# The last residual as a unit-matrix product in PSUM, with a new order of work on all engines

**Profile.** How to read it: one execution, slowest core, us unless ns; L and a number is a source line. 1 busy time by engine, 2 the same in 40 slices (tenths; PEclk the granted TensorE clock), 3 DMA queues, 4 the chain that set the end, 5 groups by cost and what they waited for, 6 DMA issues and landing times.

```text
span 3360.8 us, 56669 instructions
## 1 busy us (share of the span) xinstructions
PE 2990.8 (89%) x19904; PEld 1769.7 (53%) x19904; DVE 3044.2 (91%) x4381; ACT 2186.5 (65%) x4145; POOL 1751.5 (52%) x996
## 2 busy tenths in 40 slices
PE   3489999999999999999999999999999999999887
PEld 1145555555555555555555555555555555555555
DVE  2889999999999999999999999999999999999872
ACT  2457666766666666766676776666677666676542
POOL 1545556554556555455655555655555565555530
PEclk8689999999999999999999999999999999999777
DMA  3434444334444333444433344442344443334400
GB/s 120 125 76 123 105 120 123 85 87 97 123 102 123 104 85 82 120 105 120 123 91 82 95 123 102 123 108 83 82 118 111 114 123 99 83 86 108 97 4 8
DMA packets 206963, 335.11 MB, mean 100 GB/s; under 512 B 35836, under 2 KB 185436, under 8 KB 202588
## 3 DMA queue, kind: packets, MB, share of 16 engines
q1 hardware_dynamic: 202928, 329.17, 38.7%
q10 hardware_dynamic: 3756, 2.33, 0.2%
HBM read 268.38 MB, written 62.99 MB: 99 GB/s over the span
## 4 chain that ended last, share of the span: by engine, by line
PE 40%; DVE 32%; ACT 16%; issue 10%; POOL 1%; DMA 1%; ACTq 0%; SPq 0%; DVEq 0%; POOLq 0%
DVE u L877 13%; DVE u L870 9%; DVE mpad L991 7%; PE PS L1180 6%; PE PS L1093 5%; PE PS L1190 4%; ACT region L789 4%; PE PS L1049 3%; ACT PS L642 2%; PE PS L1162 2%; PE PS L1198 2%; PE PS L1083 2%; ACT cv L696 2%; PE PS L1076 2%; ACT h L743 1%
## 5 line engine op out<-in xcount | busy, mean ns | idle before, releaser
L556 POOL TENSOR_TENSOR u<-dtxr,Bb 128x788 f32<-128x788 f32 x768 | 1327.7, 1731 | 1331.8 <-DVE u L870 736.3
L877 DVE TENSOR_TENSOR_SCAN u<-PS,u 128x394 f32<-128x394 f32 x1536 | 1454.2, 963 | 86.2 <-ACT PS L642 73.0
L642 ACT ACTIVATE PS<-dtr,negA 128x392 f32<-128x392 f32 x1536 | 901.1, 592 | 559.2 <-DVE u L877 546.5
L870 DVE TENSOR_TENSOR u<-u,Cb 128x788 f32<-128x788 f32 x768 | 796.7, 1037 | 2.1 <-DMA Cb<-scr 2.1
L789 ACT ACTIVATE region<-PS 99x788 f32<-99x788 f32 x384 | 311.5, 834 | 180.2 <-PE PS L1180 178.9
L1162 PE MATMUL PS<-kh,q 32*99 32x197 f32 x3072 | 345.5, 356 | 90.6 <-DVE mpad L991 43.5
L991 DVE TENSOR_REDUCE mpad<-PS 99x4 f32<-99x788 f32 x384 | 364.2, 963 | 27.9 <-PE PS L1162 25.1
L1162 PEld LDWEIGHTS PS<-kh,q 32*99 32x99 f32 x3072 | 228.8, 165 | 273.3 <-DVE mpad L991 141.6
L1049 PE MATMUL PS<-u,sumR 128*32 128x394 f32 x3072 | 343.7, 520 | 21.9 <-DVE u L870 20.5
L1180 PE MATMUL PS<-q,kh 32*99 32x197 f32 x3072 | 289.6, 382 | 8.7 <-ACT region L789 2.6
L1180 PEld LDWEIGHTS PS<-q,kh 32*99 32x99 f32 x3072 | 197.0, 179 | 118.2 <-ACT region L789 51.9
(11 more groups left out here) (133 smaller groups left out, 4350.9 us busy)
## 6 DMA issues: line engine op xcount, KB each, us to landing
dtr<-dts SPq DMA_DIRECT2D x384, 197.0 KB, 4.9
dtxr<-dxs SPq DMA_DIRECT2D x384, 197.0 KB, 5.1
region<-in_x_dram SPq DMA_DIRECT2D x32, 1176.0 KB, 5.3
Bb<-scr SPq DMA_DIRECT2D x512, 49.2 KB, 4.8
Cb<-scr SPq DMA_DIRECT2D x512, 49.2 KB, 4.5
dts<-dt SPq DMA_DIRECT2D x32, 591.0 KB, 3.0
dxs<-dtx SPq DMA_DIRECT2D x32, 591.0 KB, 3.8
hdump<-hT SPq DMA_DIRECT2D x32, 394.0 KB, 5.4
```

The source lines that it names most:

```text
L556: TT(u[k % NU][:], dtxr[:, g:g + 2, :], Bb[:, m:m + 1, :].to_broadcast([128, 2, T]), ALU.mult).then_inc(input_term, u_done.step(k))
L642: A(images(PS[:, EB + i, 0:T])[:, :, 1:], images(dtr[:, SR * c + h + i, :])[:, :, 1:], ACT.Exp, scale=negA[:, c, h + i, m:m + 1]).then_inc ...
L870: TT(u[k % NU][:], u[k % NU][:], Cb[:, m:m + 1, :].to_broadcast([128, 2, T]), ALU.mult).then_inc(c_applied, hc_done.step(k))
L877: V.tensor_tensor_scan(u[k % NU][:, i, :], PS[:, EB + i, 0:T], u[k % NU][:, i, :], 0.0, ALU.mult, ALU.add).then_inc(scanned, h_done.step(( ...
```

**Old kernel.**

| what | before |
|---|---|
| time, median of 3 runs | 3361.42 us (3356.67 to 3367.79) |
| the profiled execution's own time | 3362.56 us |
| its span | 3360.8 us |
| PE busy | 2990.8 us (89%) |
| DVE busy | 3044.2 us (91%) |
| ACT busy | 2186.5 us (65%) |
| POOL busy | 1751.5 us (52%) |
| chain of waits, by engine | PE 40%, DVE 32%, ACT 16%, issue 10% |

**Task.**

```python
h = patch_embed(x)                                   # (64, 197, 192)
h = layernorm(h + mamba(h, w_in, w_conv, w_xproj, w_dt, b_dt, a_log, d_param, w_out))
qkv = h @ W_qkv.T + b_qkv + top2_lora(h)             # 8 experts, rank 16
attn = softmax(q @ k.T * scale)                      # 12 heads of 16
h = layernorm(h + (attn @ v) @ W_proj.T + b_proj)    # the tail: residual, statistics, last pass
```

**Change tried.** The residual of the tail goes to TensorE: after the three products of the projection, a fourth one with the unit matrix adds `h1` into the same PSUM tile. The addition on DVE is gone. The statistics on DVE and the last pass on ACT read PSUM, and the banks `proj0` and `proj1` are free once the last pass has read them, where they were free after the addition. All four tables are new.

```diff
 PE_PLAN = {
-    1: ["f xz1", "a out0", "f xz2"], 2: ["a out1", "f xz3", "f xz4"], 3: ["a h1T", "a gate"],
-    4: ["z proj0", "f xz5", "z proj1"], 5: ["a spread", "a q0", "a q1"], 7: ["f bc"], 8: ["a q2"],
-    9: ["a k0", "a k1"], 10: ["a s0", "a k2", "a v0", "a s2"], 11: ["a s1"], 12: ["a s4"],
-    13: ["a s5", "a s6", "e patch0"], 14: ["a s3", "a s8"], 15: ["a s9", "a v1"],
-    16: ["a s7", "e patch1", "a s10", "e xz0", "a s11"], 17: ["a m", "a t2"],
-    18: ["a t1", "a t0", "a t3", "a pv0", "a t4", "a t5", "a pv1"], 19: ["a t6", "a t7"],
-    20: ["a pv2", "a t8", "a t9", "a pv3"], 21: ["a t10", "a t11"], 22: ["a pv4"], 23: ["a pv5", "a r"],
+    0: ["f xz1"], 1: ["a out0", "f xz2"], 2: ["a out1", "f xz3"], 3: ["f xz4", "a h1T"],
+    4: ["f xz5", "a gate", "z proj0", "f bc"], 5: ["z proj1", "a spread"], 7: ["a k1"],
+    8: ["a v0", "a q2", "a k0"], 9: ["a k2", "a q0"], 10: ["a q1", "e patch0", "a s0", "a s1"],
+    11: ["a s2", "a s5", "a s4"], 12: ["a s3"], 13: ["a v1", "a s9", "a s6"], 14: ["a s11", "e patch1"],
+    15: ["a s8", "a s7", "a s10"], 16: ["e xz0", "a m"], 17: ["a t2", "a t1", "a t0", "a t3", "a pv0"],
+    18: ["a t4", "a t5", "a pv1"], 19: ["a t7", "a t6", "a pv2"], 20: ["a t9", "a t8"], 21: ["a pv3"],
+    22: ["a t11", "a t10", "a pv4"], 23: ["a pv5", "a r"],
 }
 ACT_PLAN = {
-    0: ["f xz1"], 2.5: ["f xz2"], 3: ["f xz3"], 3.5: ["a dev"], 4: ["a h1T"], 5: ["a gate", "f xz4"],
-    5.5: ["f xz5"], 6: ["a wr"], 6.5: ["f silu"], 7: ["z dev", "a q0"], 7.5: ["f bc"], 8.5: ["a q2"],
-    9.5: ["z fin"], 10: ["a k0", "a k1", "a q1"], 12: ["a k2"], 12.5: ["a v0"], 13: ["f abs", "f ep"],
-    13.5: ["f square"], 15.5: ["f lp"], 16: ["f large"], 16.5: ["f relu", "a v1"], 17.5: ["a e2", "a e1"],
...
+    0: ["f xz1"], 1.5: ["f xz2"], 2.5: ["f xz3", "a dev"], 3: ["f xz4"], 3.5: ["a h1T", "f xz5"],
+    4.5: ["f silu"], 5: ["a gate", "a wr"], 6: ["f bc", "z dev"], 6.5: ["z fin"], 9: ["a k1", "a v0"],
+    9.5: ["f abs"], 10: ["a q2", "a k0"], 10.5: ["f ep"], 11.5: ["a k2", "a q0", "a q1"], 12: ["f square"],
+    12.5: ["f lp"], 13: ["f large"], 13.5: ["a v1"], 14.5: ["f relu"], 16: ["e xz0"], 16.5: ["a e2", "a e1"],
...
 }
 DVE_PLAN = {
-    1: ["a yz2"], 2: ["a stats0"], 4: ["a stats1"], 4.3: ["f conv2"], 6: ["a gate1"], 6.3: ["a gate2"],
-    6.6: ["f conv1", "z res"], 7: ["a aw"], 7.3: ["z stats"], 10.6: ["s yz0"], 12: ["a max0"],
-    13.3: ["a max2"], 13.6: ["a max1", "a max4"], 15.3: ["a max5", "e hT0", "a max6"], 15.6: ["a max3"],
-    16: ["a max8"], 16.3: ["a max9"], 16.6: ["f chosen"], 17.3: ["e hT1", "a max7"], 17.6: ["a max10"],
-    18: ["a max11", "a m", "s yz1"], 20: ["e conv0"],
+    0.6: ["a yz2"], 3: ["a stats0"], 3.3: ["a stats1"], 3.6: ["f conv2"], 4: ["f conv1"],
+    5.6: ["a gate1", "a gate2"], 6.3: ["z stats"], 7: ["a aw"], 11: ["s yz0"],
+    13.6: ["a max0", "a max1", "e hT0", "a max2", "a max5"], 14: ["a max4", "a max3"],
+    14.3: ["f chosen", "a max9"], 15.3: ["a max6"], 15.6: ["a max11"],
+    16.3: ["a max8", "e hT1", "a max7", "a max10"], 17: ["a m"], 17.3: ["s yz1"], 18: ["e conv0"],
 }
 POOL_PLAN = {
-    0: ["z on"], 7: ["z shift"], 14: ["f series", "f small"], 16: ["f dt", "f dtx"],
+    0: ["z on"], 6: ["z shift"], 11: ["f series", "f small"], 14: ["f dt", "f dtx"],
 }
...
# order of the tail's events on DVE, and who empties its banks
-        z_dve = Order(["res0", "res1"] + [f"ft{t}" for t in range(NTILE)] + [f"fv{t}" for t in range(NTILE)])
+        z_dve = Order([f"ft{t}" for t in range(NTILE)] + [f"fv{t}" for t in range(NTILE)])
...
-                      "out1": ("a_act", "norm3"), "proj0": ("z_dve", "res0"), "proj1": ("z_dve", "res1"),
+                      "out1": ("a_act", "norm3"), "proj0": ("z_act", "fin1"), "proj1": ("z_act", "fin3"),
...
# ACT, "fin"
-                        A(fin[:, t, :], fin[:, t, :], ACT.Identity, scale=rs[1][:, t:t + 1],
+                        A(fin[:, t, :], PS[0:ROWS, bank(f"proj{t // 2}"), (t % 2) * EMB:(t % 2 + 1) * EMB], ACT.Identity, scale=rs[1][:, t:t + 1],
                           bias=shift[:, t:t + 1]).then_inc(end_act, z_act.step(f"fin{t}"))
...
# DVE, "res" and "stats"
-                if what == "res":
-                    for k in range(2):
-                        dve.wait_ge(end_pe, z_pe.count(z, f"proj{k}"))
-                        TT(fin[:, 2 * k:2 * k + 2, :],
-                           PS[0:ROWS, bank(f"proj{k}"), 0:2 * EMB].rearrange("p (t e) -> p t e", e=EMB),
-                           h1[z.parity][:, 2 * k:2 * k + 2, 0:EMB], ALU.add).then_inc(end_dve, z_dve.step(f"res{k}"))
                 if what == "stats":
                     for t in range(NTILE):
-                        dve.wait_ge(end_dve, z_dve.count(z, f"res{t // 2}"))
-                        V.bn_stats(st[1][:, t, :], fin[:, t, :]).then_inc(end_dve, z_dve.step(f"ft{t}"))
+                        dve.wait_ge(end_pe, z_pe.count(z, f"proj{t // 2}"))
+                        V.bn_stats(st[1][:, t, :], PS[0:ROWS, bank(f"proj{t // 2}"), (t % 2) * EMB:(t % 2 + 1) * EMB]).then_inc(end_dve, z_dve.step(f"ft{t}"))
...
# PE, "proj"
                     for j in range(HC):
-                        last = MM(dst, o[:, j, cols(t)], wo_sb[:, j, :], start=(j == 0), stop=(j == HC - 1))
+                        MM(dst, o[:, j, cols(t)], wo_sb[:, j, :], start=(j == 0), stop=False)
+                    last = MM(dst, id_sb[0:ROWS, 0:ROWS], h1[z.parity][:, t, 0:EMB], start=False, stop=True)
                 last.then_inc(end_pe, z_pe.step(what))
```

More of the change, by code:

```diff
@@ L324, in tower_kernel @@
         READ = {"e_dve": (embed_dve, e_dve), "e_act": (embed_act, e_act), "f_act": (front_act, f_act),
-                "a_act": (attn_act, a_act), "a_dve": (attn_dve, a_dve), "z_dve": (end_dve, z_dve)}
+                "a_act": (attn_act, a_act), "a_dve": (attn_dve, a_dve), "z_act": (end_act, z_act)}
         emptied_by = {"patch0": ("e_dve", "hT0"), "patch1": ("e_dve", "hT1"), "xz0": ("e_act", "tap0"),
                       "bc": ("f_act", "bc"), "out0": ("a_act", "norm1"),
-                      "out1": ("a_act", "norm3"), "proj0": ("z_dve", "res0"), "proj1": ("z_dve", "res1"),
+                      "out1": ("a_act", "norm3"), "proj0": ("z_act", "fin1"), "proj1": ("z_act", "fin3"),
                       "h1T0": ("a_act", "h1T0"), "h1T1": ("a_act", "h1T1"), "gate": ("a_dve", "gd"),
```

**Outcome.** Change in run time: +1.8%.

| | before | after |
|---|---|---|
| time, median | 3363.67 us (4 runs) | 3423.70 us (3420.96 to 3430.93, 4 runs) |
| ratio, 95% interval | | 1.0182 (1.0160 to 1.0203) |
| span of the profiled execution | 3360.8 us | 3422.3 us |
| PE, DVE busy | 2990.8, 3044.2 us | 3032.8, 3031.5 us |
| mean granted TensorE clock | 0.935 | 0.910 |

A forecast was written before the change was run, and what follows sets the result against it. DVE and PE were taken to bound each pair in alternate stretches. Of 35 us to win if DVE sets the pace, the balanced order was to win about two thirds: 3361 less 22 is 3339 us, range 3295 to 3395.

The forecast's parts named there:

- two unfavourable cases: Whole kernel: PE sets the pace, some 45 us more; or PE idles at steps 11 to 13, about 3400 us.
- 45 us more if PE sets the pace: Whole kernel: if PE bound it throughout, the added products would cost some 45 us.
- the fuller engine: Full pipeline: DVE, busy 95.4 of 100 us, would fall to about 94.3 with the new tables, PE rising to about 94.
- two thirds of 35 us: Whole kernel: 35 us go if DVE sets the pace throughout; the balanced order wins about two thirds, 22 us.
- the sum: Whole kernel: 35 us off if DVE sets the pace, some 45 more if PE does; 22 us taken as won.
- 1.1 us a pair come off DVE: Tail: removing 64 additions of 553 ns takes 34.7 us off DVE, 1.1 us for each of 32 pairs.
- 128 products cost 42 to 59 us: Projection on PE: added products of 0.33 to 0.46 us each, about 1.5 us a pair, on the chain.
- The strongest way to the other side: Steps 11 to 13: score products waiting for the first row maximum idle PE; added products paid in full, about 3400 us.

**Why the prediction was wrong.**

The prediction was 3339 us, faster, with a range up to 3395. The kernel went from 3363.7 to 3423.7 us. Its own two unfavourable cases, 45 us more if PE sets the pace (3406) and "about 3400 us", both lay above that range.

**The main cause.** With the new order of work, the granted clock of TensorE is at its lower level (1.2 in place of 2.4 GHz) for 14.2 us a pair in place of 7.3; 7.7 of it are in steps 11 to 17, where the kernel before had none. These steps hold the first block of score products, which use 32 rows of the array and mostly stand behind a row maximum of DVE. DVE then waits for products that take longer. In one pair of the trace, the six v products (they make v for the attention) took 4.1 us (2.0 at full clock), and DVE stood still for 3.0 us for the score product behind them; in pairs where the clock fell later it waited 1.7 us for a product behind the slowed second patch product. A second slow stretch makes part of the 1.9 us a pair for which DVE waits in step 22; 0.9 of it stay at full clock.

Two things show that it is the clock that makes these waits, and not the order of the products alone. First, pairs of the changed kernel itself: where the clock was down for only 3.4 us in steps 11 to 17, in five of 20, DVE waited 0.40 us there, as before the change (0.39), and the pair took 99.12 us (before 99.13); where it was down for 10.2 to 13.7 us, DVE waited 3.7 us and the pair took 102.8. A pair of each kind ran alike up to the point where the clock fell in one of them (PE busy for 18.31 and 18.32 of 19 us), so the fall comes first and the wait after it. Second, products that do nothing but fill: with 20 of them a pair at the right places the clock was full in 18 pairs of 20, a pair took 99.17 us in place of 101.20, and the kernel 3374.1 us in place of 3423.7. Put elsewhere, fillers did not shorten the kernel: 20 ahead of the first block's score products alone gave 3421.8 us, since they delayed the first row maxima, 7 gave 3439.5, and 7 with 6 in the second block 3441.2.

The new tables are enough to make the loss: with them and the old tail, without any added product, the kernel took 3447.5 us against 3362.7, and the clock was down for 17.9 us a pair.

The Trainium skill, "TensorE: Matmul & The Clock Gate", section "A second HAM failure mode: psum-queue depth-cycling", tells of a kernel whose TensorE idled briefly between groups of products as it went round the PSUM banks, and whose clock swung between half and full for it. This trace agrees in the picture: the score products share two pairs of banks, with short waits between them, and the clock swings between its two levels. That the short waits are the reason is not shown: with PE busy for 18.3 of 19 us and one wait of 0.69 us at their end, the clock was then down for 14 us in one pair, and stayed full for 6.5 us more in another.

**"With the new tables the fuller engine falls from 95.4 to about 94.3 of 100; the balanced order wins two thirds of 35 us."** This is the step that failed. It took the time of a table from the busy sums of the engines. The new order does move PE's work into the stretch where DVE binds (of the q products two and not three; the third is in step 8 in both), but what counts there is when a given product is ready for DVE. DVE was busy for 92.1 of the same 100 us, and its idle time a pair rose from 4.5 to 7.0 us, so nothing of the 35 us reached the time. No term of the sum had the clock in it, though its rows showed the projection at 2.77 and at 1.95 us for the same six products, the first partly at the lower level. The two levels were taken as the spread of a price, and not as something that differs with the order of the work.

**"1.1 us a pair come off DVE."** Right in kind, smaller in size. With the new tables, moving the addition to PE took 0.8 us a pair of busy time off DVE (95.01 to 94.22). Against the kernel before it is 0.45.

**"128 products cost 42 to 59 us, at a place on the chain; with the old tables I would expect a loss."** The price was right: at full clock PE went on 0.33 us after the start of such a product, 42 us in all. The loss in the old tables came too, and larger: 3468.5 us, with one q product and the last pass moved so that the banks come free. The added products stand ahead of the one that spreads the expert weights, for which DVE now waited 123.8 us in place of 30.9; what the two moved entries have in this was not parted. In the new tables the tail's move costs nothing net: the kernel with the new tail is 24 us faster than the one with the old.

**"The strongest way to the other side: PE idles at steps 11 to 13 for the first row maximum, about 3400 us."** The right block, the wrong mechanism and still too small a time. PE's waits for the row maxima did grow, from 43.5 to 98.7 us in all, but singly they were short (0.69 us in a stretch of the trace ahead of a fall of the clock), and the first maxima ran nearly without a gap. The loss came after them, in steps 14, 16 and 22, with the clock at its lower level.

What stays open: the kernel before also spends 7.3 us a pair at half clock, and no run filled that. The changed kernel loses its 50 us by the clock, but its order is not shown to be as good as the old one at full clock, and the pairs speak against it: two pairs of the kernel before with 3.4 us at the lower level took 97.1 us, and the filled kernel's pairs with none took 98.9, about 0.6 us of that from step 13, where its fillers stand. Why the clock falls with one order of the same score products and holds with another was not isolated; putting the old order of this block into the changed kernel gave 3669 us, with clock and waits both worse. The last 12 us against the kernel before were not followed.

**What to carry to other kernels.**

When two engines are both over 90% busy, a new order of the work is not priced by their busy sums: look for the product that each long wait ends on, and what stands ahead of it in its engine's order. Read the granted clock by stretches of one period, not only its mean: here it fell in blocks of score products, and large products behind them took up to twice as long. Where the same period comes many times, compare those in which the clock fell early, late or little: that parts the clock from the order without any further run. A few filling products in a copy of the kernel test the same, if they are put where TensorE waits and not where they delay what the other engine needs next.

**What was not expected of the hardware.**

- The granted clock fell to its lower level although PE counted as busy for 18.32 of the 19 us before; the last 6 us ahead of the fall were mostly score products of 32 rows, with one wait of 0.69 us among them. In another pair the same work, with the same wait, left it full for 6.5 us more. Twenty products of 128 rows by 112 columns a pair (about 0.3 us each with their weight load) lifted the mean from 700 to 2600 us from 0.93 to 1.00.
- More work on an engine that was 92% busy from 700 to 2600 us made the kernel 50 us faster: PE busy rose to 96%, and the pair became 2.0 us shorter.
- The last pass on ACT read PSUM at 503 ns a tile where it had read SBUF at 532; the statistics on DVE took 352 ns from PSUM and 344 from SBUF.
